# A graph-network and mixer layer: feature-wise mixer placed behind the first projections, and the last products and most of the propagation placed beside the last gather

## The edit

Four things change. The mixer is computed transposed, 128 features by 1250 nodes at a time in six chunks (`mix_rows`, `mix_take`, `mix_high`, `mix_logits`, `mix_exp`, `mix_out`), from group 62 of the first pass on, every six groups; its result goes to DRAM (`mixt`). The biases and `x` are added up there too (`base`). The root product leaves the two passes, so the sums start from the bias (copied on chip) and nothing is loaded back. The propagation is applied to `h1` before the product with `W_gcn`, in two parts: columns 0 to 511 (`turn`, `prop`, `back`, `convA`, `convB`, tiles 0 to 9) and columns 512 to 767 (the same steps, tiles 10 to 19). A static list (`tail`) puts the root products, the output products of the mixer (`outA`, `outB`) and the first part of the propagation between the 181 sums of the last gather; the second part follows behind the last sum. All of it is in `graph_block`; the four blocks behind it are gone. In the gathers, waits of POOL come once per two or four blocks; the last gather has 16 buffers instead of 8. The selectors of the two blocks of a sum are made by one VectorE instruction.

```diff
--- before.py
+++ after.py
...
-    "ra": (N, CA),
-    "rb": (N, CB),
+    "mixt": (D, N),
+    "base": (N, D),
     "w": (N, D),
+    "gp": (N, D),
...
     COUNT_AT, COUNT_END = 178, GA - 3
-    SUM_AT, SUM_END = GA + 7, GB - 3
...
+    SUM_AT, SUM_END = GA + 5, GB - 2
+    ORDER_AT, MIX_AT, MIX_STEP, BASE_AT = 14, 62, 6, 104
...
+    mixing_at = {MIX_AT + MIX_STEP * k: k for k in range(KC)}
+    base_at = {BASE_AT + 4 * t: t for t in range(T)}
...
+    def spread_steps(first):
+        steps = []
+        for s in range(T + 2):
+            if s < T:
+                steps.append(("turn", first + s))
+            if s >= 2:
+                steps += [("convA", first + s - 2), ("convB", first + s - 2)]
+            if 1 <= s <= T:
+                steps.append(("back", first + s - 1))
+            if s < T:
+                steps.append(("prop", first + s))
+        return steps
+    COST = {"rootA": 4.2, "rootB": 4.3, "outA": 4.2, "outB": 2.1, "turn": 1.1, "convA": 2.8, "convB": 1.5, "back": 0.5, "prop": 6.9}
+    beside = [("rootA", t) for t in range(T)] + [("rootB", j) for j in range(T // 2)]
+    for t in range(T):
+        beside += [("outA", t), ("outB", t)]
+    beside += spread_steps(0)
+    whole = sum(COST[kind] for kind, _ in beside)
+    tail, done, c = [], 0.0, 0
+    for kind, i in beside:
+        tail.append((kind, i))
+        done += COST[kind]
+        while c < NSB and (c + 1) * whole <= (done - 6.0) * NSB:
+            tail.append(("sum", c))
+            c += 1
+    tail += [("sum", c) for c in range(c, NSB)] + spread_steps(T)
+    RING = ("rootA", "rootB", "outA", "outB", "convA", "convB", "back", "prop")
+    ring = [("y", g) for g in range(GB)] + [e for e in tail if e[0] in RING]
+    at = {e: q for q, e in enumerate(ring)}
...
+                def mix_take(k):
...
+                    nc.scalar.activation(mw[:, 0:832].rearrange("p (a n) -> p a n", a=2), psum[:, 3:5, 0:416], ACT.Copy).then_inc(msd, 1)
...
+                    nc.scalar.activation(msq[:, 0:832].rearrange("p (a n) -> p a n", a=2), psum[:, 3:5, 0:416], ACT.Square,
+                                         accum_out=ms[:, 0:1]).then_inc(msd, 1)
...
+                def mix_high(k):
+                    act.wait_ge(mfd, k + 1)
+                    nc.scalar.activation(nh[:, :], msq[:, :], ACT.Copy, scale=fac[:, :]).then_inc(mhi, 1)
+                def mix_exp(k):
+                    act.wait_ge(mmx, k + 1)
+                    nc.scalar.activation(mpi[:, 0:832].rearrange("p (a n) -> p a n", a=2), psum[:, 3:5, 0:416], ACT.Exp,
+                                         bias=mmax[:, 0:1], accum_out=mes[:, 0:1]).then_inc(mex, 1)
+                    nc.scalar.activation(mpi[:, 832:N], psum[:, 5, 0:418], ACT.Exp, bias=mmax[:, 0:1],
+                                         accum_out=mes[:, 1:2]).then_inc(mex, 1)
...
+                    if kind == "prop":
+                        t, cn = i % T, phase(i)[0]
+                        act.wait_ge(mm, made(kind, i))
...
+                        nc.scalar.activation(pt[i % 2][:, 0:cn], psum[0:NT, bank_of(kind, i), 0:cn], ACT.Copy, scale=dinv[:, t:t + 1]).then_inc(pv, 1)
...
+                def mix_rows(k):
+                    pe.wait_ge(qlo, k + 1)
+                    if k:
+                        pe.wait_ge(mex, 2 * k)
+                    for j, (c0, cn) in enumerate(COLS):
+                        for i in range(KC):
+                            last = split_mm([psum[:, 3 + j, 0:cn]], qh[:, i, :], ql[:, i, :],
+                                            [(ath[:, i, c0:c0 + cn], atl[:, i, c0:c0 + cn])], i == 0, i == KC - 1)
+                    last.then_inc(mwd, 1)
+                def mix_logits(k):
+                    pe.wait_ge(mlo, k + 1)
+                    for j, (c0, cn) in enumerate(COLS):
+                        nc.tensor.matmul(psum[:, 3 + j, 0:cn], mask[:, :], nh[:, c0:c0 + cn], start=True, stop=False)
+                        last = nc.tensor.matmul(psum[:, 3 + j, 0:cn], mask[:, :], nl[:, c0:c0 + cn], start=False, stop=True)
+                    last.then_inc(mlg, 1)
...
+                for kind, i in tail:
+                    if kind == "sum":
+                        sums(NSB + i)
+                    if kind == "rootA":
+                        if i == 0:
+                            pe.wait_ge(wlo, ROOT + 1)
+                        rows(claim(kind, i), ROOT, [(i, 0, CA)])
+                    if kind == "rootB":
+                        if i == 0:
+                            pe.wait_ge(wlo, ROOT + 2)
+                        rows(claim(kind, i), ROOT + 1, [(2 * i, 0, CB), (2 * i + 1, CB, CB)])
+                    if kind in ("outA", "outB"):
+                        u, cn = (WOUT, CA) if kind == "outA" else (WOUT + 1, CB)
...
+                        pe.wait_ge(oto, i + 1)
+                        for k in range(KC):
+                            last = split_mm([o[:, 0:cn]], oh[i % 2][:, k, :], ol[i % 2][:, k, :],
+                                            [(wh[slot_of(u)][:, k, 0:cn], wl[slot_of(u)][:, k, 0:cn])], k == 0, k == KC - 1)
...
+                    if kind == "turn":
+                        pe.wait_ge(cdg, i + 1)
+                        if i:
+                            pe.wait_ge(clo, 3 * i)
+                        else:
+                            pe.wait_ge(ga, NSB)
+                        for k in range(T):
+                            last = nc.tensor.transpose(psum[0:NT, 5 + k // 4, (k % 4) * NT:(k % 4 + 1) * NT],
+                                                       cf[:, k * NT:(k + 1) * NT], ident[0:NT, 0:NT])
+                            if k in (3, 7, 9):
+                                last.then_inc(ctd, 1)
+                    if kind == "prop":
+                        cn, xh, xl_ = phase(i)[0:3]
+                        o = claim(kind, i)
+                        pe.wait_ge(xlo, T * (i // T + 1))
+                        pe.wait_ge(clo, 3 * i + 3)
+                        for k in range(T):
+                            last = split_mm([o[:, 0:cn]], ch_[:, k, :], cl_[:, k, :], [(xh[:, k, :], xl_[:, k, :])], k == 0, k == T - 1)
+                        last.then_inc(mm, 1)
+                    if kind == "back":
+                        claim(kind, i)
+                        pe.wait_ge(pv, i + 1)
+                        nk = phase(i)[4]
+                        for k in range(nk):
+                            last = nc.tensor.transpose(psum[:, bank_of(kind, i), k * NT:(k + 1) * NT], pt[i % 2][:, k * 128:(k + 1) * 128], ident[0:NT, 0:NT])
+                        last.then_inc(mm, 1)
+                    if kind in ("convA", "convB"):
+                        u, cn = (GCN, CA) if kind == "convA" else (GCN + 1, CB)
+                        k0, nk = phase(i)[3:5]
+                        o = claim(kind, i)
+                        if i == 0:
+                            pe.wait_ge(wlo, u + 1)
+                        pe.wait_ge(plo, i + 1)
+                        for k in range(nk):
+                            last = split_mm([o[:, 0:cn]], ph[i % 2][:, k * NT:(k + 1) * NT], pl[i % 2][:, k * NT:(k + 1) * NT],
+                                            [(wh[slot_of(u)][:, k0 + k, 0:cn], wl[slot_of(u)][:, k0 + k, 0:cn])], k == 0, k == nk - 1)
...
-                pool.nop(nofuse=True)
-                nc.gpsimd.dma_start(acc_a, tiled(scr["ra"])).then_inc(al, 16)
...
+                for b in range(NB):
+                    if b >= SLA and b % G == 0:
+                        pool.wait_ge(gp, (b - SLA) // G + 1)
+                        pool.nop(nofuse=True)
                     pool.indirect_dma_start(out=vals[:, b:b + 1], out_offset=None, in_=scr["inv"],
-                                            in_offset=bass.IndirectOffsetOnAxis(table[:, b, 4:5].bitcast(U32), 0)).then_inc(vg[b % SL], 16)
...
+                pool.wait_ge(gp, NSB)
                 pool.nop(nofuse=True)
-                nc.gpsimd.dma_start(acc_b, tiled(scr["rb"])).then_inc(al, 16)
-                for n in range(NB, 2 * NB):
-                    fetch_rows(n)
+                for b in range(NB):
+                    if b >= SLB and b % 4 == 0:
+                        pool.wait_ge(gp, NSB + min(b + 3 - SLB, NB - 1) // G + 1)
+                        pool.nop(nofuse=True)
+                    pool.indirect_dma_start(out=fetched(NB + b), out_offset=None, in_=scr["yb"],
...
+                def mix_out(k):
+                    dve.wait_ge(mlg, k + 1)
+                    nc.vector.tensor_reduce(mmax[:, 0:1], psum[:, 3:5, 0:416], AX.XY, ALU.max)
+                    link(nc.vector.tensor_reduce(mmax[:, 1:2], psum[:, 5, 0:418], AX.X, ALU.max))
+                    link(nc.vector.tensor_tensor(mmax[:, 0:1], mmax[:, 0:1], mmax[:, 1:2], ALU.max))
+                    nc.vector.tensor_scalar(mmax[:, 0:1], mmax[:, 0:1], -1.0, None, ALU.mult).then_inc(mmx, 1)
+                    dve.wait_ge(mex, 2 * k + 2)
...
```

(135 more changed lines are left out.)

801 lines of the change are left out of this document (440 added, 361 removed).

## The computation

```python
xn = _layernorm(x)
# graph encoder
seg = edge_type * n + dst
agg = segment_sum(xn[src], seg, num_segments=34 * n)
cnt = segment_sum(ones, seg, num_segments=34 * n)
mean = agg.reshape(34, n, -1) / maximum(cnt, 1.0).reshape(34, n, 1)
h1 = einsum('rni,rio->no', mean, W_rel) + xn @ W_root + b_rgcn
xw = h1 @ W_gcn
dinv = rsqrt(segment_sum(ones, dst, num_segments=n) + 1.0)
out = segment_sum(xw[src] * (dinv[src] * dinv[dst])[:, None], dst, num_segments=n)
gnn = out + xw * (dinv * dinv)[:, None] + b_gcn
# mixer
w = (xn @ w_qkv).reshape(1, n, 12, 64).transpose(0, 2, 1, 3)
w_normed = w / maximum(sqrt(sum(w * w, axis=2, keepdims=True)), 1e-12)
Pi = softmax(sum(w_normed * w_normed, axis=-1) * temp, axis=-1)        # over the nodes
Pi_norm = Pi / (sum(Pi, axis=-1, keepdims=True) + 1e-08)
dots = einsum('bhn,bhnd->bhd', Pi_norm, w * w)[:, :, None, :]
mix = (-(w * Pi[..., None]) / (1.0 + dots)).transpose(0, 2, 1, 3).reshape(1, n, -1) @ w_out + b_out
x = x + gnn + mix[0]
h = _layernorm(x)
x = x + ffn(h)        # norms, routing of 188 nodes, their attention, feed-forward; not touched by the change
```

## Where the time went without the edit

| | us |
|---|---|
| time, median of 3 (lowest to highest) | 4326.41 (4319.85 to 4335.71) |
| the profiled execution: its own time | 4333.94 |
| the profiled execution: span of the trace | 4332.2 |
| TensorE (PE) busy | 3648.4 (84%) |
| VectorE (DVE) busy | 1982.1 (46%) |
| ScalarE (ACT) busy | 1067.5 (25%) |
| GpSimd (POOL) busy | 1547.7 (36%) |

### Its profile

How to read it: one execution, slowest core, us unless ns; L and a number is a source line. 1 busy time by engine, 2 the same in 40 slices (tenths; PEclk the granted TensorE clock), 3 DMA queues, 4 the chain that set the end, 5 groups by cost and what they waited for, 6 DMA issues and landing times. The chain is left out here.

```text
span 4332.2 us, 53227 instructions
## 1 busy us (share of the span) xinstructions
PE 3648.4 (84%) x19676; PEld 3154.8 (73%) x19676; DVE 1982.1 (46%) x4247; ACT 1067.5 (25%) x1678; POOL 1547.7 (36%) x1437
## 2 busy tenths in 40 slices
PE   5999999999999997999999997566579563989746
PEld 4777777888888886888888887444469463877536
DVE  5500000355555552555555553666643586214353
ACT  1221212111112112333333433333321110123201
POOL 0588881000000004777777775777720000000000
PEclk9999999999999998999999998556579785989867
DMA  3344343322322226555555555333341023011212
GB/s 117 93 108 106 96 108 100 101 84 83 96 85 83 84 83 162 165 169 172 161 171 169 165 168 146 103 109 113 109 86 40 0 97 95 26 52 39 65 41 92
DMA packets 254680, 448.65 MB, mean 104 GB/s; under 512 B 45653, under 2 KB 125588, under 8 KB 254172
## 3 DMA queue, kind: packets, MB, share of 16 engines
q1 hardware_dynamic: 182310, 292.26, 21.2%
q0 software_dynamic: 72112, 153.00, 13.8%
HBM read 285.92 MB, written 158.83 MB: 103 GB/s over the span
## 5 line engine op out<-in xcount | busy, mean ns | idle before, releaser
L144 PE MATMUL psum<-r_wh,ath 128*125 128x512 f32 (+1 forms) x4320 | 1500.0, 347 | 4.2 <-ACT ys L559 4.2
L145 PE MATMUL psum<-r_wl,ath 128*125 128x512 f32 (+1 forms) x4320 | 1478.4, 342 | 0.0
L147 PE MATMUL psum<-r_wh,atl 128*125 128x512 f32 (+1 forms) x4320 | 1474.7, 341 | 0.0
L144 PEld LDWEIGHTS psum<-r_wh,ath 128*125 128x125 f32 x4320 | 822.9, 190 | 107.6 <-issue 2.8
L145 PEld LDWEIGHTS psum<-r_wl,ath 128*125 128x125 f32 x4320 | 821.7, 190 | 101.7
L147 PEld LDWEIGHTS psum<-r_wh,atl 128*125 128x125 f32 x4320 | 820.8, 190 | 102.9
L559 ACT ACTIVATE ys<-psum 125x512 f32<-125x512 f32 x540 | 322.4, 598 | 1760.9 <-PE psum L147 1743.3
L769 DVE SCALAR_TENSOR_TENSOR yl<-yg,edge_weights,yh 128x512 fp32r<-128x512 f32 (+1 forms) x724 | 445.1, 615 | 484.6 <-ACT yh L544 483.3
L625 PE MATMUL psum<-yh,sel 128*125 128x512 f32 (+1 forms) x724 | 319.7, 443 | 312.2 <-DVE yl L769 312.1
L544 ACT ACTIVATE yh<-yg,edge_weights 128x512 fp32r<-128x512 f32 (+1 forms) x724 | 424.6, 611 | 469.7 <-DMA yg<-scratch_ya,table 198.8
L674 POOL DMA_INDIRECT scratch_table<-records x330 | 417.2, 1264 | 243.9 <-DVE records L850 143.7
(11 more groups left out here) (334 smaller groups left out, 3611.7 us busy)
## 6 DMA issues: line engine op xcount, KB each, us to landing
scratch_ya<-ys SPq DMA_DIRECT2D x340, 250.0 KB
r_raw<-in_L_gnn_W_rel SPq DMA_DIRECT2D x34, 1536.0 KB, 8.9
scratch_yb<-ys SPq DMA_DIRECT2D x170, 250.0 KB
r_raw<-in_L_gnn_W_rel SPq DMA_DIRECT2D x34, 768.0 KB, 6.5
edge_weights<-scratch_inv,table POOLq DMA_INDIRECT x362, 3.9
yg<-scratch_ya,table POOLq DMA_INDIRECT x362, 4.5
yg<-scratch_yb,table POOLq DMA_INDIRECT x362, 2.9
scratch_table<-records POOLq DMA_INDIRECT x330, 4.3
```

What stands on the lines that cost most here:

```text
L144: nc.tensor.matmul(o, lh, rh, start=start, stop=False)
L145: nc.tensor.matmul(o, lh, rl, start=False, stop=False)
L147: last = nc.tensor.matmul(o, ll, rh, start=False, stop=stop)
```

## A guess before measuring

TensorE was taken to bound the passes and GpSimd's issue the last gather, with 378 us of serial blocks behind it. Terms: 36 - 28 + 30 - 273 = -235, so about 4090 us, range 4010 to 4180.

## On the chip

Faster: a run takes 4.4% less time than it did.

The changed kernel takes 4140.61 us (median of 4, 4138.34 to 4142.19) against 4331.06 us before in the same comparison: ratio 0.9563, 95% interval 0.9543 to 0.9582, so 190 us faster. Forecast were 4090 us and a range of 4010 to 4180.

The account below looks back on a forecast made before the run.

Parts of the forecast that it names:

- the first pass gets 36 us longer: First pass: root matmuls leave (-40 us), mixer and logits matmuls come (+66), waits and a shorter counting stage add 10.
- the load of the accumulator ahead of the last gather costs 28 us: Before the last sums: the 32.46 us idle for the accumulator's load nearly goes, -28 us.
- 0 for that pass: Second pass: TensorE loses 20 us of root product, but gathers set its pace, so 0 us.
- the last gather grows by 30 us: Last gather: some 380 us of TensorE work fit in 476, but fixed queue order makes some gathers wait, +30 us.
- the waits in the stretch behind the last sum: Behind the last gather: about 77 us of TensorE work, with waits 105 instead of 378 us, -273.
- the ring: Last propagation tiles: counts load waits for earlier conv sums, next conv sums for those counts; 15.0 us a tile; not forecast.
- the higher clock: Tail from the last gather: denser work should hold a granted clock above 0.60; left out of the sum.

## Review

### Why the prediction was right, and which step missed

The change made the kernel 190 us faster, 4331 to 4141 us, a ratio of 0.9563 (0.9543 to 0.9582). The forecast was 4090 us, from 4326 us before.

**The main cause: products that had a stage of their own now run beside a gather that GpSimd paces.** The stretch from the last gather to the norm fell from 380 to 152 us, and all other stretches together grew by 34. With the same work and only the order changed, all products behind the last gather's sums, the kernel took 4448 us, 308 us more than the changed kernel and 117 more than the kernel before. So the rewriting (no separate blocks, a mixer by features, no accumulator loads) brings no gain without the overlap, in the form that it has here: behind the gather the products also waited for their loads. With only the first part of the propagation put behind the sums it took 4269 us: that part alone is worth 128 us of the 308. Each of these two orders was run once; the differences are far above the spread of 21 us at most that the repeated kernels show. The last gather grew by only 30 us, because its pace is GpSimd's issue of 362 indirect DMAs of about 1 us and a gap of 0.30, together some 470 us, whatever TensorE does beside it.

**Point by point.** The forecast said that the first pass gets 36 us longer (the mixer in, the root product out). Measured: the first row gather starts 32.7 us later. That TensorE sets this stage was shown by leaving two of the three products of the mixer's projection out: the gather starts 40.4 us earlier.

It said that the load of the accumulator ahead of the last gather costs 28 us, nearly all of VectorE's idle time of 32.46 us there. From the first row gather to the first gather of `yb` 26.6 us were gained, but that the two numbers agree is luck, as they are made up otherwise. Of the 32.46 us, 14.8 had passed before the load was even issued, because GpSimd first waited for stored products to land before the gather may read them, and that wait stays (30.76 us before, 26.91 after). The load then took 17.6 us, and the first eight gathers were issued beside it. 6 us were gained ahead of the last gather, and 11 us inside it, where GpSimd had stood still with its eight buffers full. The other 20 came at the start of the first gather, that of `ya`, where the same kind of load had stopped GpSimd in the same way (60 gathers in the first 100 us before, 75 after). The forecast counted 0 for that pass: it looked at the steady rate, which indeed did not change (148 gathers in 200 us before and after), and not at the pass's beginning.

It said that the last gather grows by 30 us, as some gathers wait on the fixed order. It set the 362 gathers against the 476 us from VectorE's start at 2708, while GpSimd had begun at 2692.68 and then paused for 11 us; the pace of 1.31 us comes out at 1.30 by that. Measured: 29.7, but that is a sum of the 11 us pause that went and some 40 us of new waiting. With the products behind the sums GpSimd waited 1.2 us for VectorE to free buffers, in the changed kernel 42.8 us. The mechanism was as forecast, and the match of the size in part luck: three kernels with the same gather and another order or buffering only behind it took 510, 517 and 518 us for a stretch that the changed kernel did in 521.

**The step that missed: the waits in the stretch behind the last sum.** The forecast priced this stretch by TensorE's work, 77 us, plus waits of 28, 105 us in all. It took 151.8, and the term accounts for 45 of the 50 us by which the total is off; most of the rest is that the kernel before measured 4331 us beside the changed one, not 4326. Of the ten last tiles of the propagation, the sixth to the tenth took 15.0 us each, the fifth 16.3, and in them TensorE was busy 9.4 us a tile. The counts of the next tile (its part of the count matrix) were asked for only when the conv sums of an earlier tile (VectorE's additions of the product with `W_gcn`) were done, behind a store and another load in the SyncE queue; they landed 11.8 us later; and VectorE, in its fixed order, added the next conv sums only behind those counts. Issuing that one load ahead of the wait for the conv sums, with one buffer as before, brought 4099 us (ratio to the kernel before 0.9457, 0.9441 to 0.9473); a second buffer for the counts brought 4094 us (0.9460, 0.9436 to 0.9485) and tiles of 8.5 us. Six tiles at 8.5 us instead of 15.0 to 16.3 are 40 us, which is nearly all that the term missed. With two buffers the stretch took 109.7 us, of which TensorE was busy 81: without the ring the forecast's 77 and 28 us nearly hold. The forecast allowed 28 us for all waits and named no load. I had expected the second buffer to be needed, as I took the 11.8 us for the load's own time. At least 5.3 of them were the 750 KB of transfers ahead of it, as the load issued ahead of them was there within 6.5.

**The clock.** In the last gather TensorE's granted clock was 0.60 of full speed before (between its two levels of 1.2 and 2.4 GHz), 0.50, the lower level throughout, with no products between the sums, and 0.87 with them. TensorE was busy 278 of 492 us, 214 of 488 and 401 of 522 in the three. A matmul of the sums took 482 and 416 ns on the mean (its two forms) at 0.50, and 333 and 308 at 0.87, so the 2090 matmuls of the changed kernel kept TensorE busy only 401 us where 720 had taken 214. The forecast named the higher clock and left it out of the sum. It helped the products to fit; how much no run separates. The Trainium skill, in "Trainium Architecture — The Big Picture", section "What this means for kernel authors", says that "PE runs at 1.2 or 2.4 GHz depending on recent activity"; the three clocks of the same stretch agree.

### What to carry to other kernels

When a stage is paced by one engine's issue, ask which later work needs only results that exist already, and put it into that stage; then check by the order alone (the same work behind the stage) that the gain is the overlap. Price a stage by its loads too: follow, for one tile, when each load is issued, what stands ahead of it in its queue, and whether the wait that issues it depends on the load itself. An idle time put down to "issue" or to one load may hold another engine's wait ahead of that load, and that part stays when the load goes. A term that comes out right in size may still be made up otherwise than forecast, so compare its parts.

### What the runs showed of the hardware

I had not expected the DMA rate to bound the last tiles. With the load moved ahead or doubled, the queue moves 1.10 MB a tile (a 322 KB load of counts, a 375 KB load and a 375 KB store), and the stretch runs flat at the same rate, 129 GB/s from 3260 to 3303 us with the load moved ahead. With two buffers ScalarE still waits 0.53 to 0.65 us for the counts of each tile there. The DMA view of 3255 to 3300 us in the run with two buffers (busy tenths, GB/s, and the queue's share of the 16 engines):

```profile
DMA  3333333333333333333333333333333333333232
GB/s 124 133 131 128 130 131 128 126 128 131 143 134 128 128 129 133 116 131 131 128 129 126 127 130 134 126 134 141 129 127 129 132 128 131 128 123 82 71 82 96
...
q1 hardware_dynamic: 1964, 5.58, 32.1%
```

About 130 GB/s at a third of the 16 DMA engines; 1.10 MB at 130 GB/s are 8.4 us, which is the tile of 8.5 us that was measured. The Trainium skill, "DMA: Bandwidth & Descriptors", section "Why a DMA increments its semaphore by 16 and not by 1", says that a DMA is spread over the largest number of engines up to 16 that divides its outermost sizes; for 125 partitions that would be 5 of 16, 31 per cent, an estimate by that rule. The share of 32.1 per cent is close to it.

Transfers of the same size in the same queue go faster with 128 partitions. In the feed-forward part of the changed kernel, from 4026 to 4034 us, three weight loads of 384 KB with 128 partitions each are all that moves, but for a bias of 1.5 KB and 10 KB of instructions:

```profile
DMA  0000000028469999986869999999998630000000
GB/s 0 0 0 0 0 0 0 0 77 141 95 182 346 343 341 275 243 109 126 164 141 266 312 346 325 343 341 341 340 266 210 169 95 13 0 0 0 0 0 0
```

That is nine tenths of the engines at about 340 GB/s where the loads run back to back, against three tenths at 130. It speaks for the number of partitions as the cause. No run changed that number alone, so it is not shown strictly.
